# Delta-rule attention in an audio tower: sums over the first 32, 40, 48, 56 steps held as 64x64 states made by TensorE

## The chip, the core and the metric

One core of a Trainium2 chip. The metric is the device time of one execution in microseconds; lower is better. The engines are TensorE (PE; its weight loads are PEld), VectorE (DVE), ScalarE (ACT), GpSimd (POOL) and SyncE (SP), which issues all DMA transfers. The clock that the rows call PEclk is the granted clock of TensorE, as a share of 2.4 GHz.

## What is computed

The input is 64 audio sequences. Each is cut into 158 frames of 128 values (an MDCT, done as a product with a table); then come a layer norm, one attention layer with a delta rule, and a feed-forward layer with 8 routed and 2 shared experts. The attention layer runs over the 64 sequences as its *steps* (S = 64), with the frames as its batch: 8 heads, D = 64, so that each frame and head is one *chain* of 64 steps. Its second half is the part that matters here:

```python
def rec_step(carry, inp):
    R, h = carry
    zt, kt, vt, bt = inp
    qh = softmax(h)
    v_old = einsum('bhij,bhj->bhi', R, kt)
    R = R + (bt * (vt - v_old))[..., :, None] * kt[..., None, :]
    h = zt + einsum('bhij,bhj->bhi', R, qh)
    return (R, h), h
```

The kernel does not carry R. The vectors u_s = b_s (v_s - v_old_s) depend on keys and values alone, so TensorE solves for all of them ahead of the recurrence, by powers of the masked Gram matrix of a chain's keys. What is left is h_t = z_t + sum over s <= t of u_s (k_s . softmax(h_(t-1))): two products of length t+1 for each step and chain, which must be done one step after the other.

## The kernel before

**Tiles.** A tile is two frames (2 x 64 rows on the partitions); there are 80. `tiles_and_recurrence` makes rk (keys), u and z of a tile and stores them in DRAM. TensorE works through `body` (turn_first, three rounds of products, finish_x, read_out, start_x), and nearly every product goes through one of three PSUM banks (`ring`), which ScalarE copies out (`copy_powers`, `copy_x`, `copy_z`, lines L973, L984, L994) before TensorE may take the bank again. VectorE does norms, softmax sums and masks, GpSimd the softmax's last product (`normalise`, L1107) and the norms' roots (`rstd_of`, L1100).

**Recurrence.** 16 tiles hold 256 chains, which is one *pair* of groups (g = 0, 1) with 128 chains each, one chain on each partition; there are 5 pairs. K, U and Z of a pair are loaded into SBUF; the first 8 steps in transfers of their own. A step t of group g has four parts:

- KEY: prod = K[0:t+1] * expo, where expo is the unnormalised softmax of the last h (`key_products`, L193).
- SCORE: VectorE sums each row of prod (`key_scores`, L212).
- VALUE: prod = U rows times their scores (`value_products`, L199), written transposed, so that the sums run over neighbours; ScalarE makes (t+1)//6 of the rows and the row of z (`z_row`, L258, L260).
- STATE: VectorE sums over rows (`state`, L226), then the maximum (L230); ScalarE makes the shift (L270), the exponential with its sum (L273) and h (L277).

From step 8 on (`by_pool`) GpSimd does KEY and VALUE, VectorE before that.

**Order.** Every engine has one queue, written out by hand. `PARTS` lists the parts as KEY g0, KEY g1, SCORE g0, SCORE g1, VALUE g0, VALUE g1, STATE g0, STATE g1, then the next step. `part_weight` gives each part a length, and `position` maps the sum of lengths to the tiles: tile k = 0 of a pair takes steps 0 to 7 (after a quarter of it, `LOAD_PART`), tiles 1 to 15 equal weights of the rest. Inside `body`, `recur(x, k, f, until)` puts the parts between two fractions of a tile at that place of the queue; the tile's own work stands between. The order is only that: nothing waits for a weight or a fraction.

```python
KEY, SCORE, VALUE, STATE = range(4)
PARTS = [(kind, t, g) for t in range(S) for kind in (KEY, SCORE, VALUE, STATE) for g in range(2)]
```

**Stages.** Tiles 0 to 15 run alone; tiles 16 to 79 each beside a sixteenth of pairs 0 to 3; the feed-forward part works in 40 batches of two tiles, the first 16 of them beside pair 4 (`beside_batch`), the other 24 alone. In a batch ScalarE has 40 Gelu operations (L1450).

## Time and profile before

| what | us |
|---|---|
| median of 3 executions (8320.73 to 8330.7) | 8328.26 |
| the profiled execution, its own time | 8330.32 |
| its span, first to last instruction | 8328.5 |
| GpSimd busy in it (64%) | 5326.8 |
| TensorE busy in it (71%) | 5874.8 |
| VectorE, ScalarE busy in it | 4962.5, 4421.4 |

In the timelines, a bracket behind an instruction gives the idle time of its engine just before it and what ended that; "x2" means that two like instructions are merged, and the duration is then of both. In the tables by stretch, the busy time of each engine is followed by its number of instructions. A product is written by its elements on each partition: 128x576 is 9 rows of 64.

### The profile page before, as it was taken

What the parts mean: (1) busy time and instruction counts of PE and PEld (TensorE: products, weight loads), DVE (VectorE), ACT (ScalarE), POOL (GpSimd) and SP (SyncE); (2) the same over time, 40 slices, a digit from 0 to 9 for tenths busy, and PEclk for the clock granted to TensorE, in tenths of its full rate; (3) what the DMA queues carried; (4) which work ended last, traced back from release to release, by engine and by line L of the source; (5) the groups of instructions that cost most, each with busy time, mean ns of one, the idle gap of its engine ahead of it and who ended that gap; (6) DMA issues with size and microseconds to landing.
All of it is one profiled execution on the core that took longest, in us unless ns stands there. A gap on an engine that the chain in (4) does not pass through costs nothing. (4 is left out here: it accounts for less than half of the span.)

```text
span 8328.5 us, 247014 instructions
## 1 busy us (share of the span) xinstructions
PE 5874.8 (71%) x100720; PEld 5072.0 (61%) x100720; DVE 4962.5 (60%) x8175; ACT 4421.4 (53%) x11994; POOL 5326.8 (64%) x1564
## 2 busy tenths in 40 slices
PE   8998766656766666666666666665566666699999
PEld 7777655555655555555555555554455555588888
DVE  3233767766667666667666667665566777722222
ACT  4444655544555444555544555544776665544444
POOL 1000789987789987689987689987467877600000
PEclk9999888778888777888877788777777777799999
DMA  1112100002100002100001100001100000000000
GB/s 29 25 23 82 22 16 19 17 15 77 24 16 18 18 15 64 36 16 18 18 15 50 45 21 18 15 17 49 72 12 15 10 15 10 12 17 18 19 16 13
DMA packets 417695, 213.50 MB, mean 26 GB/s; under 512 B 346762, under 2 KB 406164, under 8 KB 412436
## 3 DMA queue, kind: packets, MB, share of 16 engines
q1 hardware_dynamic: 416660, 198.56, 9.8%
q8 instruction: 789, 12.93, 0.7%
q14 instruction: 246, 2.02, 0.1%
HBM read 104.18 MB, written 94.31 MB: 24 GB/s over the span
## 5 line engine op out<-in xcount | busy, mean ns | idle before, releaser
L193 POOL TENSOR_TENSOR prod<-K,expo 128x576 f32<-128x576 f32 (+43 forms) x560 | 2866.1, 5135 | 604.3 <-ACT expo L273 602.5
L199 POOL TENSOR_TENSOR prod<-U,scores 128x512 f32<-128x512 f32 (+40 forms) x560 | 2128.6, 3865 | 125.5 <-DVE scores L212 125.5
L212 DVE TENSOR_REDUCE scores<-prod 128x1 f32<-128x64 f32 (+46 forms) x640 | 1478.6, 2317 | 1022.3 <-POOL prod L193 1021.9
L226 DVE TENSOR_REDUCE sums<-prod 128x64 f32<-128x128 f32 (+46 forms) x640 | 1523.7, 2381 | 481.1 <-POOL prod L199 266.5
L1396 PE MATMUL ffn_up<-ffn_x2T,ffn_w 128*128 128x256 f32 x3200 | 893.6, 421 | 379.7 <-ACT ffn_hid L1450 379.6
L623 PE MATMUL xps<-X,PQ 64*64 64x64 f32 x20480 | 930.5, 238 | 295.2 <-ACT PQ L977 266.6
L623 PEld LDWEIGHTS xps<-X,PQ 64*64 64x64 f32 x20480 | 819.7, 152 | 399.6 <-issue 399.0
L650 PE MATMUL ring<-PQ 64*64 64x64 f32 x20480 | 924.0, 232 | 193.5 <-ACT kqT L962 182.3
L1450 ACT ACTIVATE ffn_hid<-ffn_up,ffn_b 128x256 f32<-128x256 f32 x1600 | 692.8, 473 | 658.4 <-PE ffn_up L1396 649.6
L258 ACT ACTIVATE prod<-U,scores 128x64 f32<-128x64 f32 x3170 | 853.0, 403 | 329.6 <-DVE scores L212 328.8
L1407 PEld LDWEIGHTS ffn_dn<-ffn_w,ffn_hid 128*128 128x128 f32 x6400 | 906.2, 220 | 104.5 <-ACT ffn_hid L1450 50.6
L1407 PE MATMUL ffn_dn<-ffn_w,ffn_hid 128*128 128x128 f32 x6400 | 910.8, 303 | 63.2 <-ACT ffn_hid L1450 46.6
L646 PE MATMUL ring<-PQ 64*64 64x64 f32 x15360 | 665.2, 225 | 404.9 <-ACT PQ L973 393.7
L650 PEld LDWEIGHTS ring<-PQ 64*64 64x64 f32 x20480 | 812.5, 148 | 202.5 <-issue 202.4
L1396 PEld LDWEIGHTS ffn_up<-ffn_x2T,ffn_w 128*128 128x128 f32 x3200 | 594.8, 207 | 542.8 <-ACT ffn_hid L1450 474.8
L1107 POOL TENSOR_TENSOR soft<-expd,rowinv 128x512 f32<-128x512 f32 x240 | 247.4, 1047 | 918.3 <-DVE rowinv L821 917.8
L646 PEld LDWEIGHTS ring<-PQ 64*64 64x64 f32 x15360 | 573.1, 139 | 423.3 <-issue 421.9
L270 ACT ACTIVATE shift<-minus_max,einv 128x1 f32<-128x1 f32 x630 | 184.9, 294 | 1048.9 <-DVE minus_max L230 1047.9
L973 ACT COPY PQ<-ring 128x512 f32<-128x512 f32 x960 | 548.1, 585 | 280.5 <-PE ring L650 280.3
L1471 POOL TENSOR_TENSOR ffn_rstd<-ffn_vareps,ffn_minus_half 128x2 f32<-128x2 f32 x40 | 27.7, 692 | 1023.9 <-DVE ffn_vareps L1501 1023.0
L984 ACT COPY X<-xps 128x512 f32<-128x512 f32 x960 | 559.5, 585 | 177.0 <-PE xps L623 171.6
L1525 DVE SCALAR_TENSOR_TENSOR ffn_acc<-ffn_dn,ffn_cw,ffn_acc 128x128 f32<-128x128 f32 x800 | 242.2, 343 | 688.1 <-PE ffn_dn L1407 687.6
(116 smaller groups left out, 8420.1 us busy)
## 6 DMA issues: line engine op xcount, KB each, us to landing
rk_scratch<-soft SPq DMA_DIRECT2D x160, 128.0 KB, 2.6
u_scratch<-X SPq DMA_DIRECT2D x160, 128.0 KB, 2.7
z_scratch<-zrow SPq DMA_DIRECT2D x160, 128.0 KB, 2.8
ffn_hs<-h_scratch SPq DMA_DIRECT2D x160, 128.0 KB, 2.8
K<-rk_scratch SPq DMA_DIRECT2D x10, 1792.0 KB, 19.4
U<-u_scratch SPq DMA_DIRECT2D x10, 1792.0 KB, 23.5
Z<-z_scratch SPq DMA_DIRECT2D x10, 1792.0 KB, 27.0
frames<-in_frames SPq DMA_DIRECT2D x80, 96.0 KB, 2.8
```

Of the source, the lines that this page charges most:

```text
L193: eng.tensor_tensor(self.prod[g][:, 0:n, :], self.K[g][:, 0:n, :], self.expo[g][:].unsqueeze(1).to_broadcast([P, n, D]), ALU.mult).then_in ...
L199: eng.tensor_tensor(self.value_rows(g, t, m, n), self.U[g][:, m:n, :], self.scores[g][:, m:n].unsqueeze(2).to_broadcast([P, n - m, D]), AL ...
L212: dve.tensor_reduce(self.scores[g][:, 0:n], self.prod[g][:, 0:n, :], AX_X, ALU.add).then_inc(self.score_ok[g], 1)
L226: dve.tensor_reduce(self.sums[g][:, t % 2, :], self.value_rows(g, t, 0, n + 1).rearrange("p s d -> p d s"), AX_X, ALU.add).then_inc(self.s ...
L258: act.activation(self.value_rows(g, t, row, row + 1).rearrange("p s d -> p (s d)"), self.U[g][:, row, :], ACT.Identity, scale=self.scores[ ...
L623: return pe.matmul(xps[u // 2][w, h, :], Q[u][w, n, :], rhs, start=False, stop=last, skip_group_check=True)
L646: pe.matmul(bank[w, n * S:(n + 1) * S], Q[u][w, n, :], PW[u][w, n, :], start=True, stop=True)
L650: sq = pe.matmul(bank[w, (4 + n) * S:(5 + n) * S], PW[u][w, n, :], Q[u][w, n, :], start=True, stop=True)
L984: act.copy(X[s][:], xps[s][:]).then_inc(x_ok, 1)
L1396: pe.matmul(up[slot][:, 0:T], w1[:, e, f * P:(f + 1) * P], x2T[par][:], start=True, stop=True)\
L1407: last = pe.matmul(dn[e % 2][:, k * IN:(k + 1) * IN], hid[e % 2][:, f, k * P:(k + 1) * P], w2[:, e, f, :], start=(f == 0), stop=(f == FC - 1))
L1450: act.activation(hid[e % 2][:, f, :], up[n % 3][:, 0:T], ACT.Gelu, bias=b1[:, n:n + 1])\
```

## The change

Steps 0 to 31 stay as they are. For the others, the sum over the first L steps (L = 32, 40, 48, 56, the `LEVELS`) is no longer taken over rows: it is the matrix S_L = sum over s < L of k_s u_s^T, 64x64 for each chain, and step t uses the largest L <= t and a *tail* of t - L + 1 steps, 1 to 8, by rows as before.

- TensorE makes the four matrices of each chain at the end of each tile (`make_levels`: 64 products of 64x64), from X[1] (u) and `rkrow`, a copy of the keys that a new DMA from SBUF to SBUF keeps. ScalarE copies each bank out (`copy_level`), and SP stores each in two DMAs to the new DRAM tensor `s_scratch` (`store_levels`), 128 KB each. Reuse of the ring's banks is counted anew (`LEVEL`, `UNUSED`).
- In a step t >= 32 GpSimd's KEY part has two products: keys of the tail times expo, into `tailprod`, and rows 4 to 63 of the state (60 rows of 64) times one element of expo each, written transposed into `prod`. ScalarE makes rows 0 to 3. Its VALUE part is the tail's u rows times their scores, 1 to 8 rows. VectorE's scores are of the tail alone; its sums have 64 + tail + 1 columns in place of t + 2.
- K and U are kept for 32 steps only, as KU; two states (SA, and KU once step 31 is done), two tails and 32 rows of Z take the remaining space. The next level is loaded after each 8 steps (`end_octave`), at the end of the tile in which they were done, and half of Z is reloaded there. At a pair's begin SP also waits until the states are stored.
- `part_weight` has new numbers, so that tiles 1 to 5 now take steps 8 to 31 and tiles 6 to 15 steps 32 to 63, about 3.25 each (before: tiles 1 to 4 and 5 to 15, 3.75 falling to 2.1 each). Some of VectorE's and GpSimd's tile work stands at other fractions.

```diff
+OCTAVE = 8
+OCTAVES = S // OCTAVE
+STATE_FIRST = 32
+LEVELS = tuple(range(STATE_FIRST, S, OCTAVE))
+RESIDENT = STATE_FIRST // OCTAVE
-TURN0, ROUND, KEYS, LAST, TEMP, NORMED, READOUT, RING_USES = 0, 4, 16, 19, 23, 25, 26, 27
-OWN_USES = RING_USES - 4
+TURN0, ROUND, KEYS, LAST, TEMP, NORMED, READOUT, LEVEL, UNUSED, RING_USES = 0, 4, 16, 19, 23, 25, 26, 27, 31, 33
+OWN_USES = UNUSED - 4
...
-    return (1.0, 1.0, 1.0, 6.0)[kind] + (t + 1) * ((0.35, 1.0, 0.35, 1.0)[kind] if t >= 8 else 1.0) * 0.6
+    return 0.5 + 0.03 * t if t < POOL_FIRST else 0.35 + 0.065 * (t + 1) if t < STATE_FIRST else 2.3
...
+def state_form(t):
+    return t >= STATE_FIRST
+def tail(t):
+    return (t - STATE_FIRST) % OCTAVE + 1
+def columns(t):
+    return D + tail(t) + 1 if state_form(t) else t + 2
+ACT_STATE_ROWS = 4
...
-        self.K = [sb(f"K{g}", [P, S, D]) for g in range(2)]
-        self.U = [sb(f"U{g}", [P, S, D]) for g in range(2)]
-        self.Z = [sb(f"Z{g}", [P, S, D]) for g in range(2)]
-        self.prod = [sb(f"prod{g}", [P, S + 1, D]) for g in range(2)]
+        self.KU = [sb(f"KU{g}", [P, 2, STATE_FIRST, D]) for g in range(2)]
+        self.SA = [sb(f"SA{g}", [P, D, D]) for g in range(2)]
+        self.tailKU = [sb(f"tailKU{g}", [P, 2, 2, OCTAVE, D]) for g in range(2)]
+        self.Z = [sb(f"Z{g}", [P, STATE_FIRST, D]) for g in range(2)]
+        self.prod = [sb(f"prod{g}", [P, (D + OCTAVE + 1) * D]) for g in range(2)]
+        self.tailprod = [sb(f"tailprod{g}", [P, OCTAVE, D]) for g in range(2)]
         self.expo = [sb(f"expo{g}", [P, D]) for g in range(2)]
...
+        for g in range(2):
+            sp.wait_ge(self.h_ok[g], S * x + OCTAVE * (m + 1))
             sp.sem_inc(self.held, 1)
+            sp.dma_start(self.chains(self.h_d, x, g, OCTAVE * m, OCTAVE),
+                         self.Z[g][:, rows, :].rearrange("p t d -> p (t d)")).then_inc(self.h_out[g], 16)
+            n = m + 2 - RESIDENT
+            if 1 <= n < len(LEVELS):
+                self.load_state(sp, x, g, n)
+            if 2 <= n < len(LEVELS):
+                self.load_tail(sp, x, g, n)
+        if m < RESIDENT:
+            for g in range(2):
+                sp.wait_ge(self.h_out[g], 16 * (OCTAVES * x + m + 1))
+                sp.sem_inc(self.held, 1)
+                sp.dma_start(self.Z[g][:, rows, :].rearrange("p t d -> p (t d)"),
+                             self.chains(self.z_d, x, g, OCTAVE * (m + RESIDENT), OCTAVE))\
+                    .then_inc(self.octave_in[g][m], 16)
...
+    def state_products(self, pool, x, t, g):
+        n, m = tail(t), ACT_STATE_ROWS
+        pool.wait_ge(self.hexp_ok[g], (S - 1) * x + t)
+        pool.tensor_tensor(self.tailprod[g][:, 0:n, :], self.tail_of(g, t, 0),
+                           self.expo[g][:].unsqueeze(1).to_broadcast([P, n, D]), ALU.mult).then_inc(self.kprod_ok[g], 1)
+        pool.tensor_tensor(self.value_columns(g, t, m, D), self.state_of(g, t)[:, m:D, :],
+                           self.expo[g][:, m:D].unsqueeze(2).to_broadcast([P, D - m, D]), ALU.mult)
+    def tail_products(self, pool, x, t, g):
+        n = tail(t)
+        pool.wait_ge(self.score_ok[g], S * x + t + 1)
+        pool.tensor_tensor(self.value_columns(g, t, D, D + n), self.tail_of(g, t, 1),
+                           self.scores[g][:, 0:n].unsqueeze(2).to_broadcast([P, n, D]), ALU.mult)\
             .then_inc(self.uprod_ok[g], 1)
...
             elif kind == STATE:
                 self.next_state(act, x, t, g)
     def on_pool(self, pool, x, parts):
...
         if t:
             act.wait_ge(self.hexp_ok[g], (S - 1) * x + t)
...
-                else:
-                    self.value_products(pool, x, t, g)
...
-def tiles_and_recurrence(nc, recurrence, frames_d, mdct_d, wslow_d, gamma_d, beta_d, masks_d, res_d, rk_d, u_d, z_d):
+            if kind == KEY and state_form(t):
+                if tail(t) == 1:
+                    pool.wait_ge(self.octave_in[g][LEVELS.index(t)], 64 * (x + 1))
+                self.state_products(pool, x, t, g)
+            elif kind == KEY and by_pool(t):
+                if t == POOL_FIRST:
+                    pool.wait_ge(self.loaded[1], 96 * (x + 1))
+                self.key_products(pool, x, t, g)
+            elif kind == VALUE and by_pool(t):
```

At the end of a tile, and in the order of GpSimd's queue:

```diff
+            def keep_rk(j):
+                if not (isinstance(j, int) and j == 0):
+                    sp.wait_ge(ring_full, OWN_USES * j)
+                    sp.sem_inc(held, 1)
+                sp.dma_start(rkrow[:], soft[:, 2, :]).then_inc(rkrow_in, 16)
+            def store_levels(i):
+                for n in range(len(LEVELS)):
+                    sp.wait_ge(ring_read, OWN_USES * i + own(LEVEL + n) + 1)
+                    sp.sem_inc(held, 1)
+                    for w in range(2):
+                        sp.dma_start(s_d.rearrange("n (j w) h e d -> n w j e h d", w=2)[n, w, bass.ds(i, 1), :, :, :]
+                                     .rearrange("j e h d -> (j e) h d"), level[n][w * S:(w + 1) * S, :, :])\
+                            .then_inc(s_out, 16)
...
+                store_levels(i)
                 if k is not None:
-                    recurrence.store_h(sp, x, steps_done(position(k, 0.0)), steps_done(position(k, 1.0)))
+                    recurrence.end_octaves(sp, x, steps_done(position(k, 0.0)), steps_done(position(k, 1.0)))
...
+                pe.wait_ge(rkrow_in, 16 * (i + 1))
+                pe.wait_ge(x_ok, 12 * i + 12)
+                for n, t in enumerate(LEVELS):
+                    bank = take_ring(i, LEVEL + n)
+                    pe.sem_inc(held_pe, 1)
+                    for h in range(H):
+                        for w in range(2):
+                            rows = slice(w * S, w * S + t)
+                            last = pe.matmul(bank[CHAINS[w], h * D:(h + 1) * D], rkrow[rows, h * D:(h + 1) * D],
+                                             X[1][rows, h, :], start=True, stop=True)
+                    last.then_inc(ring_full, 1)
...
                     start_x(rest)
+                make_levels(i)
             schedule(pe, prologue, body, lambda x: None)
...
-                recur(x, k, 0.975, 1.000)
+                for n in range(len(LEVELS)):
+                    recur(x, k, 0.975 + 0.005 * n, 0.980 + 0.005 * n)
+                    copy_level(i, n)
+                recur(x, k, 0.995, 1.000)
...
-                recur(x, k, 0.00, 0.42)
+                recur(x, k, 0.00, 0.49)
                 if rest is not None:
                     normalise(rest, 0)
-                recur(x, k, 0.42, 0.46)
+                recur(x, k, 0.49, 0.53)
                 if rest is not None:
                     normalise(rest, 1)
-                recur(x, k, 0.46, 0.50)
-                if rest is not None:
-                    normalise(rest, 2)
-                recur(x, k, 0.50, 0.56)
+                recur(x, k, 0.53, 0.56)
                 if ln is not None:
                     rstd_of(ln, 0)
-                recur(x, k, 0.56, 0.60)
+                recur(x, k, 0.56, 0.58)
+                if rest is not None:
+                    normalise(rest, 2)
+                recur(x, k, 0.58, 0.70)
                 if ln is not None:
                     rstd_of(ln, 1)
-                recur(x, k, 0.60, 1.00)
+                recur(x, k, 0.70, 1.00)
```

In GpSimd's queue, steps 48 and 49 of pair 3 and the KEY parts of step 50 stood so before (prod is the products' buffer, K, U and expo as above; x2 is g0, then g1):

```order
L193 TENSOR_TENSOR prod<-K,expo 128x3136 x2
L199 TENSOR_TENSOR prod<-U,scores 128x41x64 x2
L193 TENSOR_TENSOR prod<-K,expo 128x3200 x2
L199 TENSOR_TENSOR prod<-U,scores 128x42x64 x2
L193 TENSOR_TENSOR prod<-K,expo 128x3264 x2
```

Now the VALUE parts of step 60 of pair 3 and steps 61 and 62, with tails of 5, 6 and 7 rows (tailKU; KU holds the state here, in every other octave SA does):

```order
L291 TENSOR_TENSOR prod<-tailKU,scores 128x5x64 x2
L283 TENSOR_TENSOR tailprod<-tailKU,expo 128x384
L285 TENSOR_TENSOR prod<-KU,expo 128x60x64
L283 TENSOR_TENSOR tailprod<-tailKU,expo 128x384
L285 TENSOR_TENSOR prod<-KU,expo 128x60x64
L291 TENSOR_TENSOR prod<-tailKU,scores 128x6x64 x2
L283 TENSOR_TENSOR tailprod<-tailKU,expo 128x448
L285 TENSOR_TENSOR prod<-KU,expo 128x60x64
L283 TENSOR_TENSOR tailprod<-tailKU,expo 128x448
L285 TENSOR_TENSOR prod<-KU,expo 128x60x64
L291 TENSOR_TENSOR prod<-tailKU,scores 128x7x64 x2
```

The longest product now stands in KEY, and the VALUE parts at the end of a step are short. Behind them the next row is the KEY of the next step, which needs its exponential.

In TensorE's queue, the end of the body of tile 0 before:

```order
L685 MATMUL ring<-X,PQ 64x64 x32
L571 MATMUL ab<-rkT 64x64 x16
L528 MATMUL ring<-masks,normed 128x128
L623 MATMUL xps<-T,PQ 64x64 x32
L699 MATMUL ring<-X,AT 64x64 x16
L617 MATMUL xps<-values,masks 128x512 x2
```

and now:

```order
L824 MATMUL ring<-X,PQ 64x64 x32
L710 MATMUL ab<-rkT 64x64 x16
L667 MATMUL ring<-masks,normed 128x128
L762 MATMUL xps<-T,PQ 64x64 x32
L838 MATMUL ring<-X,AT 64x64 x16
L756 MATMUL xps<-values,masks 128x512 x2
L851 MATMUL ring<-X,rkrow 64x64 x64
```

The 64 products of the levels stand behind the start of the next tile's sums (xps) and ahead of its first turns.

## Rows read from the trace of the kernel before

**Rows 1.** Windows by stage: length, busy time (instructions) of each engine, PEclk, DMA share, GB/s.
```profile
0.00:803.00 803.00, 720.41 (x18303) 617.21 (x18304) 242.19 (x732) 377.12 (x746) 71.80 (x91) 0.97 0.15 28
...
2059.00:3314.00 1255.00, 825.33 (x17931) 707.39 (x17925) 860.21 (x1224) 653.26 (x1987) 1058.75 (x304) 0.80 0.11 28
...
5838.00:7268.00 1430.00, 864.42 (x4421) 738.58 (x4419) 1011.17 (x1371) 928.75 (x2218) 1008.80 (x240) 0.76 0.06 19
7268.00:8328.00 1060.00, 1001.94 (x6582) 902.19 (x6582) 282.42 (x1217) 509.68 (x1099) 15.88 (x23) 0.96 0.07 17
```

**Rows 2.** Timeline of POOL, steps 61 and 62, pair 1: start, duration, instruction, [idle <-releaser].
```profile
3193.63 17.13 POOL L193 TENSOR_TENSOR prod<-K,expo 128x3968 f32<-128x3968 f32 x2
3210.72 12.34 POOL L199 TENSOR_TENSOR prod<-U,scores 128x3328 f32<-128x3328 f32 x2
3223.76 8.74 POOL L193 TENSOR_TENSOR prod<-K,expo 128x4032 f32<-128x4032 f32 x1 [0.69 <-ACT expo L273]
```

**Rows 3.** Timeline of DVE in the same stretch.
```profile
3210.79 4.29 DVE L212 TENSOR_REDUCE scores<-prod 128x62 f32<-128x3968 f32 x1 [4.28 <-POOL prod L193]
...
3218.19 4.34 DVE L226 TENSOR_REDUCE sums<-prod 128x64 f32<-128x4032 f32 x1
```

**Rows 4.** Windows: steps 8-31 and 32-63, in pair 1, then in pair 4 (columns of Rows 1).
```profile
2121.00:2430.50 309.50, 210.01 (x4387) 178.12 (x4387) 211.16 (x357) 178.75 (x562) 265.95 (x116) 0.80 0.10 20
2430.50:3291.00 860.50, 561.28 (x12329) 482.03 (x12331) 596.60 (x714) 432.89 (x1304) 787.91 (x183) 0.81 0.09 17
5876.70:6280.50 403.80, 248.50 (x1206) 210.95 (x1206) 235.71 (x410) 302.38 (x676) 254.39 (x101) 0.76 0.06 15
6280.50:7255.00 974.50, 607.42 (x3182) 521.39 (x3182) 730.85 (x843) 603.43 (x1461) 754.41 (x139) 0.77 0.05 12
```

**Rows 5.** Windows of line L193 alone, steps 32-63 of pair 1.
```profile
2430.50:3291.00 860.50, 0.00 (x0) 431.82 (x64) 0.81 0.09 17
```

**Rows 6.** Windows of line L199 alone, the same stretch.
```profile
2430.50:3291.00 860.50, 0.00 (x0) 315.50 (x64) 0.81 0.09 17
```

**Rows 7.** Timeline of POOL, pair 1: single products of several sizes.
```profile
2120.95 1.40 POOL L193 TENSOR_TENSOR prod<-K,expo 128x576 f32<-128x576 f32 x1 [22.66 <-ACT expo L273]
...
2124.12 1.13 POOL L199 TENSOR_TENSOR prod<-U,scores 128x512 f32<-128x512 f32 x1
...
2273.19 3.38 POOL L199 TENSOR_TENSOR prod<-U,scores 128x1280 f32<-128x1280 f32 x1
...
2861.45 5.93 POOL L199 TENSOR_TENSOR prod<-U,scores 128x2752 f32<-128x2752 f32 x1
...
3278.06 12.80 POOL L199 TENSOR_TENSOR prod<-U,scores 128x3456 f32<-128x3456 f32 x2
```

**Rows 8.** Instructions of lines L212 and L226: duration in ns min/median/max.
```profile
L212 DVE TENSOR_REDUCE scores<-prod x640: 208/2322/4421, 803.4 to 7242.5; 128x1 f32<-128x64 f32 x5, 128x3 f32<-128x192 f32 x5, 128x5 f32<-128x320 f32 x5, 128x7 f32<-128x448 f32 x5
L226 DVE TENSOR_REDUCE sums<-prod x640: 275/2376/4486, 804.1 to 7264.1; 128x64 f32<-128x128 f32 x5, 128x64 f32<-128x256 f32 x5, 128x64 f32<-128x384 f32 x5, 128x64 f32<-128x512 f32 x5
```

**Rows 9.** Timeline of ACT, pair 4: a table load ahead of the exponential.
```profile
6425.74 1.28 ACT L273 ACT_TABLE_LOAD   x1
```

**Rows 10.** Windows: one tile of the first stage.
```profile
550.00:597.00 47.00, 43.39 (x1121) 37.57 (x1119) 13.99 (x42) 22.48 (x45) 4.15 (x5) 0.96 0.13 23
```

**Rows 11.** Timeline of ACT at the end of that tile.
```profile
597.11 0.59 ACT L994 COPY zrow<-ring 128x512 f32<-128x512 f32 x1 [1.55 <-PE ring L699]
```

**Rows 12.** Timeline of PE: a group of sixteen 64x64 products.
```profile
2301.56 0.66 PE L650 MATMUL ring<-PQ 64*64 64x64 f32 x16
```

**Rows 13.** Timeline of the DMA queue on SP where pair 1 begins.
```profile
2042.54 1.59 SPq L490 DMA_DIRECT2D z_scratch<-zrow  x2
2048.62 0.36 SPq L178 DMA_DIRECT2D K<-rk_scratch  x1
```

**Rows 14.** Timeline of DVE at the same place.
```profile
2058.72 0.11 DVE L204 MEMSET expo<- 128x64 f32 x1 [7.40 <-DMA Z<-z_scratch]
```

**Rows 15.** Windows: the second tile beside pair 0, steps 8 to 15.
```profile
867.00:941.00 74.00, 53.50 (x1119) 46.05 (x1117) 51.65 (x110) 47.93 (x151) 61.91 (x40) 0.77 0.11 22
```

More of the change, by code:

```diff
@@ L138, in __init__ @@
         self.loaded = [sem(f"loaded{c}") for c in range(2)]
-        self.h_out = sem("h_out")
+        self.octave_in = [[sem(f"octave_in{g}_{n}") for n in range(len(LEVELS))] for g in range(2)]
+        self.h_out = two("h_out")
         self.start_ok = two("start_ok")
@@ L349, in tiles_and_recurrence @@
         zrow = sb("zrow", [P, HD])
+        rkrow = sb("rkrow", [P, HD])
+        level = [sb(f"level{n}", [P, H, D]) for n in range(len(LEVELS))]
         ab = [ps(f"ab{n}", [P, 512]) for n in range(3)]
@@ L1295, in body @@
                     done = steps_done(batch_position(i, 1.0))
[L1296 removed]
+                    recurrence.end_octaves(sp, PAIRS - 1, before, done)
                 store(i, par)
             def stored():
[L1300 to L1301 removed]
+                for g in range(2):
+                    sp.wait_ge(recurrence.h_out[g], 16 * OCTAVES * PAIRS)
+                    sp.sem_inc(held, 1)
             schedule(sp, prologue, body, stored)
```

192 lines of the change are left out of this document (121 added, 71 removed).

## Prediction

> **What bounds the kernel now.** I read the tables by stretch first. They show four stages [rows 1]: 16 tiles alone (803 us), four pairs of the recurrence beside 64 tiles (1255 us each, 5035 in all), the last pair beside 16 batches (1430), 24 batches alone (1060). The change touches the first three. In the first stage TensorE is busy 43.4 us of a tile's 47 [rows 10]: the tile's own chain is the bound, so whatever is put into it costs time. In the second, GpSimd has the most work, 1059 of 1255 us, and TensorE has slack. The reader should see in the stretches of steps 8 to 31 and 32 to 63 [rows 4] that these take 309.5 and 860.5 us, and that in the latter GpSimd's two recurrence products are 431.8 + 315.5 = 747.3 us [rows 5, 6], its tile work 787.9 - 747.3 = 40.6, and its waits 860.5 - 787.9 = 72.6.
>
> The timelines say why it hardly waits. GpSimd runs K0 K1 V0 V1 (KEY and VALUE parts of both groups), and K0 of the next step needs g0's exponential, which hangs on V0 alone. So VectorE's sums and ScalarE's exponential run while GpSimd does V1. For step 62 the sums of g0 end at 3222.53 [rows 3] and the next K0 starts at 3223.76, 1.23 us later, after an idle time of only 0.69 [rows 2]. V1 (about 6.2 us) covers sums (4.34) plus 1.23. **This cover is what the change takes away**: V1 becomes a product of 1 to 8 rows, and nothing else stands behind it.
>
> **A step in the new form, by GpSimd's queue.** A key product is 1.40 us for 9 rows [rows 7] and 8.74 for 63 [rows 2]: 0.18 + 0.136 a row, so the tail's (4.5 rows on average) takes 0.79. Value products are 1.13 for 8 rows and 12.80/2 = 6.40 for 54 [rows 7], a line of 0.21 + 0.115 a row: 0.73 for the tail. The product with the state is of the same form as a value product (one operand repeated along a row, output with a stride), 60 rows. The trace has none so long; its price by row goes with the stride of the output, t + 2 elements: 0.119 for 54 rows at stride 65, 5.93/43 = 0.138 at 52, 3.38/20 = 0.169 at 24 [rows 7]. The average of all in steps 32 to 63 is 315.5 us over 2614 rows, 0.121 [rows 6]. The strides will be 66 to 73. I take 7.4 us (0.123), nearest to the average and to stride 65; the ends are 7.1 and 8.3, and 10.1 at the worst.
>
> VectorE's sums take 0.275 us for 2 columns and 4.486 for 65 [rows 8], so 4.79 for 69.5; its scores fall from some 3.4 us to 0.45 and are hidden by the 7.4 of the state. Then
>
> K0 + K1 + V0 + (start of sums) + sums + exponential = 2 x (0.79 + 7.4) + 0.73 + 0.03 + 4.79 + 1.23 = 23.16 us,
>
> in which GpSimd idles some 5.3 us behind V1. Over 32 steps that is 741 us a pair, against 747.3 of products now. GpSimd's own products fall to 32 x 17.84 = 571 us, but **nearly all that it saves, 176, comes back as a wait**, since its queue has no other work to put there.
>
> **Second stage, by pair.**
> - Steps 32 to 63. Before, 860.5 - 747.3 = 113 us over 11 tiles are not products: 3.7 us of tile work and 6.6 of waits for late engines in each tile. Now they take 9.85 tiles. Of the tile work about 3/8 falls into the new idle time (the share of the parts' order behind V1), which leaves 2.3. Of the waits I take off 1.1, since scores can no longer be late. 741 + 9.85 x 7.8 = 818: **-42.5**.
> - Steps 8 to 31. The same products, spread over 5.3 tiles in place of 4. The products are 265.9 less the tile work, 251 us; of the waits, 43.6, some 12 are steps in which V1 is short even now. So each tile costs 3.7 + 7.9 = 11.6 us [rows 4], and 1.3 tiles more are **+15**, 324 us in all or 61 a tile.
> - The head. VectorE waits 7.40 us for the pair's first loads [rows 14]; they are issued 6.1 us after the last store of z begins [rows 13]. Now eight stores and the copy of keys stand in between, each about 0.7 to 0.8 us of SP's queue (1.59 for two [rows 13]), and the load waits until they have landed: **+8**. The levels at the end of that tile: **+3**.
>
> Sum -16.5, four times: **-66**.
>
> **First stage.** Each tile gets 64 products of 64x64 behind the last start of sums. Sixteen take 0.66 us in the trace and overlap to about 0.5 [rows 12]: 2.0 us, and the next tile's first turn waits until ScalarE has copied the last bank, 0.59 [rows 11] and two handovers, 1.2 in all. Four copies (2.4 us) run beside. 3.2 us a tile (2.0 to 4.5), 16 times: **+51** (32 to 72). The stores, 1 MB a tile, are off the path: DMA is busy 0.13 of the time [rows 10]. So are the loads of later states. They are issued at the end of tiles 6, 8 and 11 and first needed in tiles 8, 11 and 13, over 70 us later. SP waits there for h to land before it reloads z, with the next tile's frames behind it; these are needed only after that tile's second round of products. The extra copies cost nothing beside the recurrence, where a tile takes 77 us; without that cover they would be 3.2 again.
>
> **Third stage.** The exponential needs a table load there, 1.28 us [rows 9]: a step is 24.4 us, 782 for 32. Before, 974.5 us [rows 4] were 788 of products and this load, and 187 over 11.9 batches, 15.7 each; now 10.2 batches at 13.5, so 920: -54. Steps 8 to 31 had 403.8 - 251 - 12 - 31 = 110 us of such waits in 4.1 batches, 27 each, and get 1.2 batches more: +32. **-22**. The fourth stage is unchanged.
>
> **The sum**: -66 + 51 - 22 = -37 on the profiled execution's own 8330.3, so 8293; that execution is 2 us above the median of 8328.3, so I predict **8291 us**, slightly faster. About 0.2% (17 us) is what a measurement can tell from no change.
>
> **A rule weighed.** Key products take 431.8 us for 3104 rows [rows 5], 139 ns for 64 elements, value products 121 [rows 6]. The Trainium skill, GPSIMD Engine Reference, section 3.1 (Elementwise), gives about 2.6 cycles an element to a product of two tensors. At 1.2 GHz that is an estimate of 139 ns a row, which the key products agree with and the value products beat. By it the state's product would be 8.3 us and the time the first rival's.
>
> **Rivals.**
> 1. *The state's product costs more, and the kernel is slower.* Place: the second instruction of each KEY part, 64 in a pair, all of them on the path. At 0.138 a row it is 8.3 us, 0.9 more: +58 a pair, five times +288: **8579**. It decides from 0.125 a row on, where the gain of 37 is gone. For: the rows at strides 52 and 24. Against: at 65, the nearest stride, it is 0.119. Chance 0.18.
> 2. *The lighter queues run on time.* VectorE loses 3 us a step, and ScalarE makes 4 columns in place of 5 to 10 rows; if that removes all waits for late engines from steps 32 to 63, it saves 5.5 x 9.85 = 54 a pair, four times, and half of the 138 in the third stage: **8005**. For: VectorE is busy 597 of 860 us. Against: the new chain has no slack either, so any lateness shows. Chance 0.22.
> 3. *The tile becomes the bound in tiles 1 to 5.* Its own 50.2 us, plus ScalarE's recurrence work (178.8 - 4 x 22.5 = 89 for 24 steps, 3.7 a step [rows 4, 10]), gives 67 for 4.5 steps; with VectorE's in its place 79. At 72 in place of 61: 11 x 5.3 x 4 = +233: **8524**. For: the tile with steps 8 to 15 took 74 us with GpSimd busy 61.9 [rows 15], as 47 + 25 of ScalarE would say. Against: GpSimd's own short steps explain it as well. Chance 0.18.
>
> The forecast case, 8200 to 8380, has 0.42: 0.28 of it faster, 0.09 the same, 0.05 slower. With rival 2 and a little for favourable mixtures of the others, faster is 0.52, the same 0.09, slower 0.39. The range takes in half of rival 2 and most of rivals 1 and 3: 8070 to 8560.
>
> **What would show it.** In the profile of the changed kernel: state products near 7.4 us; GpSimd idle about 5 us before the first tail product of each step, released by ScalarE's exponential; sums near 4.8; first-stage tiles near 50.2; GpSimd's busy time down by some 900 us while the span hardly moves; steps 32 to 63 near 818, steps 8 to 31 near 324. It is wrong if the idle time is missing (another order than I read), if the product is off 7.1 to 8.3, or if the waits in each tile change by more than 2 us.

## The result, and the profile after

The changed kernel takes 8199.99 us (median of 4 runs, 8195.17 to 8205.8) against 8329.48 of the kernel before: a ratio of 0.9847, 95% interval 0.9829 to 0.9864. It is 130 us faster, 1.5%, where 37 were forecast. The profiled execution took 8201.63 us, its span 8199.8.

The windows by stage of the changed kernel answer to [rows 1], with the same columns. The boundaries are again the first scores of pairs 0, 1, 2, 4 and the end of pair 4.

```profile
0.00:916.00 916.00, 807.82 (x20512) 701.11 (x20512) 242.63 (x731) 414.93 (x811) 72.49 (x91) 0.95 0.26 48
2132.00:3348.00 1216.00, 871.86 (x19989) 755.50 (x19986) 756.11 (x1218) 632.03 (x1818) 854.62 (x368) 0.83 0.25 60
5791.00:7139.00 1348.00, 835.02 (x4422) 712.93 (x4420) 839.04 (x1375) 862.37 (x1982) 802.46 (x304) 0.77 0.10 32
7139.00:8199.00 1060.00, 1002.39 (x6582) 903.77 (x6582) 282.02 (x1217) 509.74 (x1099) 15.86 (x23) 0.96 0.07 17
```

The first stage is 113 us longer, pair 1 is 39 shorter (the four pairs together 160), the third stage 82 shorter. GpSimd's work in a pair falls from 1059 to 855 us, and the pair shortens by a fifth of that. The windows of steps 8 to 31 and 32 to 63, in pair 1 and then in pair 4, answer to [rows 4]:

```profile
2200.00:2535.00 335.00, 269.61 (x6638) 234.09 (x6637) 229.04 (x408) 218.69 (x647) 269.71 (x121) 0.92 0.26 52
2535.00:3320.00 785.00, 544.15 (x12099) 470.96 (x12099) 481.09 (x671) 370.78 (x1050) 580.60 (x242) 0.80 0.22 51
...
5829.00:6263.00 434.00, 298.37 (x1589) 257.33 (x1590) 247.68 (x477) 329.70 (x742) 255.42 (x102) 0.81 0.07 19
6263.00:7139.00 876.00, 534.38 (x2830) 454.32 (x2828) 559.96 (x805) 512.56 (x1169) 547.04 (x202) 0.77 0.09 30
```

The windows with 785 and 876 run to the end of the pair's last sums. Measured in that way those of the kernel before are 865 and 988, so steps 32 to 63 save 80 us in a pair beside tiles and 112 in the last.

**A step in the new form.** The timeline of GpSimd in a step of pair 1 in which nothing else comes between (start, duration, instruction, and in brackets the idle time before it with its releaser):

```profile
2682.44 1.14 POOL L283 TENSOR_TENSOR tailprod<-tailKU,expo 128x448 f32<-128x448 f32 x1 [6.02 <-ACT expo L377]
2683.54 7.18 POOL L285 TENSOR_TENSOR prod<-SA,expo 128x3840 f32<-128x3840 f32 x1
2690.58 1.14 POOL L283 TENSOR_TENSOR tailprod<-tailKU,expo 128x448 f32<-128x448 f32 x1
2691.67 7.20 POOL L285 TENSOR_TENSOR prod<-SA,expo 128x3840 f32<-128x3840 f32 x1
2698.74 1.90 POOL L291 TENSOR_TENSOR prod<-tailKU,scores 128x448 f32<-128x448 f32 x2
2705.95 1.27 POOL L283 TENSOR_TENSOR tailprod<-tailKU,expo 128x512 f32<-128x512 f32 x1 [5.31 <-ACT expo L377]
```

and of VectorE there:

```profile
2699.77 4.95 DVE L318 TENSOR_REDUCE sums<-prod 128x64 f32<-128x4608 f32 x1 [2.61 <-POOL prod L291]
```

These rows are the step of the forecast: two tails and two states, two short products together (1.90 us), then 5.31 us in which GpSimd has nothing, while VectorE sums and ScalarE takes the exponential. From one K0 to the next it is 23.51 us (2705.95 - 2682.44), with tails of 7 rows. The costliest groups of instructions of GpSimd in steps 32 to 63 of pair 1 (busy time, mean ns of one, idle time before):

```profile
L285 POOL TENSOR_TENSOR prod<-KU,expo 128x3840 f32<-128x3840 f32 x32 | 229.6, 7175 | 0.0
L285 POOL TENSOR_TENSOR prod<-SA,expo 128x3840 f32<-128x3840 f32 x32 | 229.1, 7158 | 0.0
L283 POOL TENSOR_TENSOR tailprod<-tailKU,expo 128x64 f32<-128x64 f32 (+7 forms) x64 | 51.0, 798 | 199.2 <-ACT expo L377 199.2
L291 POOL TENSOR_TENSOR prod<-tailKU,scores 128x64 f32<-128x64 f32 (+7 forms) x64 | 43.9, 728 | 0.0
```

So a state's product is 7.17 us, 119 ns a row, and the wait that takes the place of V1's cover is there: 199.2 us in a pair.

### The profile page after: what moved, and what is told of

Its sections match the earlier page's. It is cut to its first block and busy times, and to the rows that moved or that the text cites. A ratio compares the mean times of both kernels' runs of the same rounds, so it can differ in the third digit from the quotient of the medians.

```text
span 8199.8 us, 270532 instructions
## 1 busy us (share of the span) xinstructions
PE 6123.8 (75%) x110960; PEld 5336.7 (65%) x110960; DVE 4374.4 (53%) x8175; ACT 4305.7 (53%) x11142; POOL 4305.6 (53%) x1884
## 5 line engine op out<-in xcount | busy, mean ns | idle before, releaser
L318 DVE TENSOR_REDUCE sums<-prod 128x64 f32<-128x4288 f32 (+31 forms) x640 | 1949.1, 3046 | 657.8 <-POOL prod L291 304.5
L285 POOL TENSOR_TENSOR prod<-KU,expo 128x3840 f32<-128x3840 f32 x160 | 1147.3, 7171 | 0.0
L285 POOL TENSOR_TENSOR prod<-SA,expo 128x3840 f32<-128x3840 f32 x160 | 1145.8, 7162 | 0.0
L762 PE MATMUL xps<-X,PQ 64*64 64x64 f32 x20480 | 947.2, 240 | 263.2 <-ACT PQ L1130 196.4
L270 POOL TENSOR_TENSOR prod<-KU,expo 128x576 f32<-128x576 f32 (+11 forms) x240 | 708.2, 2963 | 534.2 <-ACT expo L377 533.2
L283 POOL TENSOR_TENSOR tailprod<-tailKU,expo 128x64 f32<-128x64 f32 (+7 forms) x320 | 255.7, 799 | 1095.0 <-ACT expo L377 1095.0
```

Of the source, the lines that this page charges most:

```text
L270: eng.tensor_tensor(self.key_rows(g, n), self.KU[g][:, 0, 0:n, :], self.expo[g][:].unsqueeze(1).to_broadcast([P, n, D]), ALU.mult).then_in ...
L283: pool.tensor_tensor(self.tailprod[g][:, 0:n, :], self.tail_of(g, t, 0), self.expo[g][:].unsqueeze(1).to_broadcast([P, n, D]), ALU.mult).t ...
L285: pool.tensor_tensor(self.value_columns(g, t, m, D), self.state_of(g, t)[:, m:D, :], self.expo[g][:, m:D].unsqueeze(2).to_broadcast([P, D ...
L318: dve.tensor_reduce(self.sums[g][:, t % 2, :], self.value_columns(g, t, 0, columns(t)).rearrange("p s d -> p d s"), AX_X, ALU.add).then_in ...
L762: return pe.matmul(xps[u // 2][w, h, :], Q[u][w, n, :], rhs, start=False, stop=last, skip_group_check=True)
```

## Two experiments that fix the cause: the states without the places, the places without the states

The diff does two things in the second stage. It brings the states, and it moves tile work of VectorE and GpSimd to other fractions of a tile. The prediction gave the second no price. These runs tell the two apart. In all experiments the time of before, measured on the same chip in the same job, is 8331 to 8332 us, 2 more than beside the changed kernel; differences to the changed kernel are across jobs and not better than that. Between the profiled executions a stage varies too: the last row of z of the first stage lands at 890 us in the changed kernel and at 895 and 898 in b2 and b3, whose code is the same up to there.

**States alone** (run a2): the changed kernel, with its VectorE and GpSimd bodies as they were. The new part weights stay with the states. The beginning of GpSimd's body (VectorE's goes back likewise):

```
             def body(i, rest, ln, x, k):
-                recur(x, k, 0.00, 0.49)
+                recur(x, k, 0.00, 0.42)
                 if rest is not None:
                     normalise(rest, 0)
-                recur(x, k, 0.49, 0.53)
+                recur(x, k, 0.42, 0.46)
                 if rest is not None:
                     normalise(rest, 1)
...
```

> The changed kernel with the tile work of VectorE and GpSimd back at the fractions of the kernel before, weights as changed. If the fewer delays of late engines (5.5 us a tile in steps 32 to 63 where 7.8 was forecast) come from these places, the delays go back up by 1 to 3 us in each of 64 tiles: 60 to 200 us slower than the changed kernel, ratio to before 0.992 to 1.01. If they come from the lighter queues of VectorE and ScalarE alone, it stays within 40 us of the changed kernel: 0.98 to 0.99.

Measured: 8308.7 us (8300.13 to 8314.69), ratio 0.997 (0.9957 to 0.9982).

**Places alone** (run b1): the kernel before, with the changed kernel's bodies of these two engines.

> The kernel before, with the tile work of VectorE and GpSimd put at the changed kernel's places in each tile (nothing of the states). Theory A: the places belong to the shape of the new steps, and help only a chain without cover; in the kernel before V1 covers a late piece, so the time stays within 0.3% of before (8305 to 8355). Rival B: the places are better whatever the form of the steps, worth some 27 us a pair as in the run with the old places: 8220 (ratio 0.987), and then the states by themselves bring only some 20 us.

Measured: 8128.62 us (8128.02 to 8132.7), ratio 0.9758 (0.9742 to 0.9775): faster than the changed kernel itself. Theory A fell, and rival B was too small. The stages of the four kernels, from first score to first score as above (us):

| stage | before | places alone | states alone | both |
|---|---|---|---|---|
| first | 803 | 806 | 915 | 917 |
| second (four pairs) | 5035 | 4829 | 4982 | 4875 |
| third | 1430 | 1431 | 1350 | 1348 |
| fourth | 1060 | 1060 | 1061 | 1060 |

The places bring 206 us to the second stage of the kernel before, and 107 to that with the states; the other stages move by 3 us at most. The states by themselves give +111, -53 and -80: **-22**. Of the 130 us of the result, then, 107 are the move of tile work and 22 the states, if the states are put in first. In the other order the places bring 203 (8331 to 8129), and the states on top of them **cost 71** (8129 to 8200): the two overlap, and the fastest of the four kernels has no states.

Why the places help stands in the waits of GpSimd in steps 32 to 63 of pair 1, in the kernel before (us in total, times, longest):

```profile
POOL soft L1107 <- DVE rowinv L821: 34.0, 10, 6.0
POOL prod L193 <- ACT expo L273: 22.3, 11, 4.2
POOL rstd L1100 <- DVE vareps L767: 16.6, 7, 4.2
```

with the new places and no states:

```profile
POOL prod L193 <- ACT expo L273: 30.5, 15, 4.2
```

and with the states at the old places:

```profile
POOL tailprod L283 <- ACT expo L377: 172.5, 25, 14.1
POOL soft L1270 <- DVE rowinv L974: 24.5, 4, 11.1
POOL rstd L1262 <- DVE vareps L920: 24.0, 8, 9.4
POOL prod L291 <- DVE scores L304: 0.9, 1, 0.9
```

GpSimd, the engine with the most work, stood 50.6 us in these steps in front of softmax rows and variances that VectorE had not made yet, because its queue reached these small products a few steps too early. Later places remove both rows. Without states the sum of waits falls from 72.9 to 30.5, 42.4 us, and the stretch by 43.5 (864.8 to 821.3). With states it falls from 221.9 to 199.2 (in the changed kernel only the wait for the exponential is left), 22.7 us, and the stretch by 24 (808.5 to 784.8): both rows go, 48.5 us, but the wait for the exponential grows by 26.7, so more than half of it ended in idle time that the new steps have anyway.

**One edit of the places** (run c1). The kernel before, with only GpSimd's three normalisations moved (0.42, 0.46, 0.50 to 0.49, 0.53, 0.58), and nothing of VectorE.

> The kernel before with one edit: GpSimd's three normalisations of the softmax stand at 0.49, 0.53 and 0.58 of a tile in place of 0.42, 0.46 and 0.50 (nothing of VectorE moved, the two roots at their old places). In the trace of before GpSimd waits there 34.0 us a pair, in steps 32 to 63, for VectorE's inverse row sums, and 16.6 us at the roots. Theory A (the gain of the places is GpSimd's own early waits, and it comes from the normalisations): 34/50.6 of the 203 us: 8195 (8165 to 8230). Rival B (the moves on VectorE bring it, GpSimd's waits only move elsewhere): 8290 to 8335.

Measured: 8191.22 us (8188.89 to 8196.45), ratio 0.983 (0.9815 to 0.9845). Theory A holds to 4 us. The waits in the same stretch of that kernel:

```profile
POOL prod L193 <- ACT expo L273: 29.1, 15, 4.2
POOL rstd L1100 <- DVE vareps L767: 10.3, 7, 3.1
POOL soft L1107 <- DVE rowinv L821: 3.3, 1, 3.3
```

Their sum is 42.7 us, 30.2 less than in the kernel before, and the stretch is 30.3 shorter (864.8 to 834.5). Three moved products, then, are worth 140 us in the kernel before, more than the whole change brought.

## Experiments on the cover and on ScalarE's share

**Is GpSimd's idle time behind V1 free?** (run c4) Four products of 6 rows on a buffer of their own stand behind V1 in each step from 32 on:

```
                 (self.tail_products if state_form(t) else self.value_products)(pool, x, t, g)
+                if g == 1 and state_form(t):
+                    row = self.idle[:, 6:7, :].to_broadcast([P, 6, D])
+                    for n in range(4):
...
+                        pool.tensor_tensor(self.idle[:, 0:6, :], row, row, ALU.mult).then_inc(self.idle_ok, 1)
```

> The changed kernel with four more products of 6 rows each by GpSimd behind V1 in each of the steps from 32 on (some 4 us, on a buffer that nothing reads), 160 steps in all. Theory A (GpSimd stands idle there, 199 us in 32 waits in steps 32 to 63 of a pair, some 5.2 us in a step without other delays): hidden but for what is over, 8200 to 8240. Rival B (the idle time is not where the steps' order puts it, or the tiles' work needs it): 4 us x 160 = 640 on top, 8600 to 8850.

Measured: 8225.35 us (8209.16 to 8225.38), 25 us above the changed kernel. In pair 1 the added products and the wait that is left are

```profile
L412 POOL TENSOR_TENSOR idle<-idle 128x384 f32<-128x384 f32 x128 | 106.5, 832 | 7.5
L285 POOL TENSOR_TENSOR tailprod<-tailKU,expo 128x64 f32<-128x64 f32 (+7 forms) x64 | 51.4, 803 | 92.0 <-ACT expo L379 92.0
```

so 106.5 us of work, 533 in five pairs, cost 25, and the wait for the exponential fell from 199.2 to 92.0. Theory A holds. The idle time is real, and GpSimd could do more there.

**More columns by ScalarE** (run b3): `ACT_STATE_ROWS = 12` in place of 4.

> The changed kernel with ScalarE making 12 of the state's 64 columns in place of 4. Theory A (steps 32 to 63 hang on GpSimd's two state products, 0.119 us a row each): 8 rows x 2 groups x 0.119 = 1.9 us off each of the 32 steps, 61 us a pair and as much in the last: 8200 less 305, so 7895, as long as ScalarE (8 more copies of about 0.29, 4.6 us a step) is in time. Rival B (ScalarE's queue, with the tile's copies and both exponentials, takes the place of GpSimd): no gain, 8200 to 8400.

Measured: 8325.54 us (8317.86 to 8332.73), no different from before (ratio 0.9983 to 1.0002), 126 above the changed kernel. Theory A fell. The window of steps 32 to 63, pair 1, and its wait:

```profile
2560.10:3364.90 804.80, 552.27 (x12100) 475.65 (x12098) 481.20 (x671) 488.37 (x1562) 521.11 (x242) 0.80 0.21 50
```

```profile
POOL tailprod L283 <- ACT expo L377: 272.1, 33, 17.2
```

GpSimd's work fell by 60 us as wanted (581 to 521), ScalarE's rose by 118 (371 to 488), and the wait for its exponential by 73. ScalarE is busy only 61% of that stretch (488.37 of 804.80), but its queue is in order, so an exponential behind eight more columns and the tile's copies comes late. That is read from the wait and from the order of the queue; no run isolates it. Between the profiled executions, 131 us apart, 79 are in the second stage, 43 in the third, and 8 in the first, where the edit has no part.

## Experiments on the levels

**In a tile of the first stage** the timeline of TensorE shows the levels and what follows them:

```profile
620.30 4.09 PE L851 MATMUL ring<-X,rkrow 32*64 32x64 f32 x128
627.99 3.68 PE L799 MATMUL ring<-masks,PQ 64*64 64x64 f32 x64 [3.60 <-issue]
```

and that of ScalarE the copies:

```profile
621.49 0.58 ACT L1153 COPY level<-ring 128x512 f32<-128x512 f32 x1 [2.41 <-PE ring L851]
622.57 0.58 ACT L1153 COPY level<-ring 128x512 f32<-128x512 f32 x1 [0.49 <-PE ring L851]
623.50 0.58 ACT L1153 COPY level<-ring 128x512 f32<-128x512 f32 x1 [0.35 <-PE ring L851]
624.44 0.58 ACT L1153 COPY level<-ring 128x512 f32<-128x512 f32 x1 [0.35 <-PE ring L851]
```

The 64 products are 128 instructions, 4.09 us; each product of these types is two in this trace. TensorE then stands 3.60 us ahead of the next tile's first turn, and that turn takes 3.68 us; in the kernel before the same place looks so:

```profile
600.95 2.52 PE L660 MATMUL ring<-masks,PQ 64*64 64x64 f32 x64 [1.96 <-issue]
```

The windows of the pause and of the turn in the changed kernel say why the turn is slower (the number behind POOL's is PEclk, the granted clock):

```profile
620.00:625.00 5.00, 4.39 (x129) 3.89 (x128) 0.00 (x0) 2.32 (x4) 0.00 (x0) 1.00 0.38 60
625.00:628.00 3.00, 0.01 (x2) 0.04 (x2) 0.00 (x0) 0.02 (x1) 0.00 (x0) 0.87 0.51 130
628.00:632.00 4.00, 4.00 (x66) 3.88 (x67) 0.00 (x0) 1.42 (x4) 0.00 (x0) 0.50 0.91 150
```

After the pause TensorE is granted 0.50 of its clock, the level of 1.2 GHz, for the whole turn. Behind the shorter pause of the kernel before, the turn's window had more:

```profile
601.00:603.50 2.50, 2.50 (x65) 2.38 (x65) 0.00 (x0) 1.12 (x3) 0.00 (x0) 0.78 0.23 53
```

One tile is not all of them. Over the 14 tile ends from 130 us on, the pause averages 1.94 us before and 3.55 now, the turn 2.49 and 3.49. A turn at full clock takes 2.08 us: six of 14 did so before, none now, and nine take 3.68. Per tile that is 3.9 us of products, 1.6 of pause and 1.0 of slower clock, 6.5 of the 7.0 us by which these tiles are longer (47.0 to 54.0).

What fills the pause stays open. The profile names nothing that TensorE waits for ("issue"), and the last copy, which the forecast made the reason for the handover, had ended at 625.02, 2.97 us ahead of the turn; it is 2.8 to 3.1 us in all 14, and was 2.8 to 3.5 in the kernel before.

**Levels ahead of the next tile's first turns** (run a3):

```
     read_out(i)
+    make_levels(i)
     if rest is not None:
         start_x(rest)
-    make_levels(i)
```

> TensorE makes the levels ahead of the start of the next tile's sums. In the first stage a tile takes 6.6 us more than before: 3.9 for 128 product instructions (64 products of two instructions each, where I had counted 64), 1.6 of waiting ahead of the next tile's first turn and 1.1 in the turns. Theory: the last two are the copy of the last bank, which the 2 us of the sums' start can cover; a tile of the first stage falls from 53.8 to about 51.5, the stage by 30 to 45 us, and 0 to 3 us in each later tile: 30 to 150 us less than the changed kernel. Rival: the wait is fetching of instructions behind the loop's branch and stays: within 15 us.

Measured: 8162.97 us (8157.1 to 8169.77), ratio 0.98 (0.9783 to 0.9816): 37 us less, at the lower end of what the theory gave. The last row of z of the first stage comes 17 us sooner, the rest is spread over the pairs. In the 14 tile ends the pause now averages 2.66 us and the turn 2.57, and eight turns take 2.08: most of the clock's share is back, and half of the longer pause. The products themselves now wait for a copied bank, 0.72 us in the tile at 608 us.

**Each level product made twice** (run a4), with the same outputs:

> Each of the 64 level products is made twice into the same place (output unchanged), so TensorE has 128 product instructions more a tile. Theory: alone they are on the path, 3.9 us a tile, 16 tiles, plus 62 us to the first stage; beside the recurrence TensorE is busy 0.72 of the time and they are mostly hidden, 0 to 1.5 us a tile: 62 to 160 us slower than the changed kernel. Rival: TensorE's chain is the bound beside the recurrence too: 3.9 us in all 80 tiles, 310 us slower.

Measured: 8489.49 us (8477.14 to 8499.42), ratio 1.0184 (1.0167 to 1.0201): +289, of which 61 in the 16 tiles of the first stage and some 57 in each of the four pairs. So the rival came nearer (310 us slower) than the theory (62 to 160): the second copy costs time in every tile. Where ScalarE waits for the levels in steps 8 to 63 of pair 1, in the changed kernel:

```profile
ACT level L1153 <- PE ring L851: 41.6, 50, 4.1
```

and with the products doubled:

```profile
ACT level L1155 <- PE ring L852: 101.2, 59, 6.1
```

**Levels cut short** (run c2): `for h in range(1)` in place of `range(H)`, so that the states of seven of the eight heads are not made.

> The changed kernel with 2 of the 16 products of each level (those of head 0); the others are left out, so that the states of the other heads are not the reference's. Copies, stores and loads stay. Theory A (the levels' TensorE time is on the path in all 80 tiles, as the run with doubled levels says: 289 us for 3.6 us a tile): 7/8 of it comes back, 8200 - 250 = 7950 (7920 to 7990). Rival B (the first copy of the levels is hidden beside the recurrence, only the doubling showed): the first stage alone, 16 x 3.4 = 54, gives 8145.

Measured: 8079.36 us (8075.52 to 8085.29), 121 less than the changed kernel: 41 in the first stage, 21 a pair. Neither theory is right. The products do cost time beside the recurrence, but seven eighths of them only 1.3 us a tile, where a second copy of all costs 3.6. That below some length the four copies by ScalarE, which stay in this run, and the handovers bound the tile's end is argued, not shown.

## Experiments on the order of a step

**Group by group from step 32 on** (run a1):

```
-PARTS = [(kind, t, g) for t in range(S) for kind in (KEY, SCORE, VALUE, STATE) for g in range(2)]
+PARTS = [(kind, t, g) for t in range(STATE_FIRST) for kind in (KEY, SCORE, VALUE, STATE) for g in range(2)]
+PARTS += [(kind, t, g) for t in range(STATE_FIRST, S) for g in range(2) for kind in (KEY, SCORE, VALUE, STATE)]
```

> From step 32 on the parts stand as KEY, SCORE, VALUE, STATE of g0, then of g1, so GpSimd runs K0 V0 K1 V1 and the sums and exponential of one group run beside the long product of the other. The theory that the wait behind the last short product (some 5 us a step) is what the saved GpSimd work turned into: a step falls from 22.7 us to GpSimd's 2 x (0.80 + 7.17 + 0.72) = 17.4, steps 32 to 63 from 785 us a pair to 560 plus about 6 us of delays a tile, at least the 54 us of ten tiles, so 600 to 660; in the last pair from 876 to 650 to 750. In all 500 to 800 us less than the changed kernel: a ratio to the kernel before of 0.89 to 0.93. The rival, that these steps are bound by TensorE's and ScalarE's tile work or by GpSimd's own rate: within 100 us of the changed kernel, 0.97 to 0.985.

Measured: 8079.22 us (8067.09 to 8084.27), ratio 0.9692 (0.9676 to 0.9708): 121 us less than the changed kernel, far from what was expected. The exponential now has the other group's products as its cover, and that wait nearly goes, but another comes. GpSimd's waits in steps 32 to 63 of pair 1:

```profile
POOL prod L292 <- DVE scores L305: 143.9, 34, 11.9
POOL tailprod L284 <- ACT expo L378: 9.4, 5, 4.6
```

Steps 32 to 63 take 740 us in pair 1, against 785, but 924 against 876 in the last pair.

**With ScalarE's columns ahead of its exponential** (run b2), the order of the parts is

```
+PARTS = [(kind, t, g) for t in range(STATE_FIRST) for kind in (KEY, SCORE, VALUE, STATE) for g in range(2)]
+PARTS += [(KEY, STATE_FIRST, 0)]
+for t in range(STATE_FIRST, S):
+    for g in range(2):
+        PARTS += [(SCORE, t, g), (VALUE, t, g)]
+        if (t, g) != (S - 1, 1):
+            PARTS += [(KEY, t + g, 1 - g)]
+        PARTS += [(STATE, t, g)]
```

> Group by group from step 32 on, but ScalarE's four columns of the next group stand ahead of its exponential of this one (order K0, then for each group SCORE VALUE, KEY of the next group, STATE); GpSimd's and VectorE's orders are those of the run with groups apart. Theory A (queue order): the lost time there came from ScalarE's columns and the z row that stand behind an exponential which waits for VectorE; now some 1 to 2 us a step are saved: 8079 less 4 x 32 to 4 x 64, so 7820 to 7950. Rival B (VectorE's queue, the scores of one group behind the sums of the other and behind tile work, is what makes GpSimd wait): 8040 to 8090.

Measured: 7810.22 us (7804.67 to 7819.62), ratio 0.9378 (0.9363 to 0.9394), 269 less than a1, a little more than theory A's range. In pair 1 steps 32 to 63 take

```profile
2443.00:3129.00 686.00, 520.71 (x12113) 450.85 (x12107) 480.79 (x673) 368.31 (x1052) 585.11 (x242) 0.87 0.25 58
```

with the same work on GpSimd, VectorE and ScalarE as in the changed kernel (and TensorE at a higher clock). That is 55 us a pair less than in a1, and GpSimd's wait for scores falls from 143.9 to

```profile
POOL prod L298 <- DVE scores L311: 80.5, 32, 11.2
```

The order of the recurrence's own parts is that of a1 on GpSimd and VectorE. But the fractions of a tile count along `PARTS`, and this edit reorders `PARTS`: in these steps 94 of VectorE's 415 tile instructions stand one STATE part earlier than in a1, and 13 of GpSimd's 50 one KEY part later. After b1 and c1 such moves can't be put at nothing. How much of the 269 us is ScalarE's four copies of some 0.3 us, and how much these moves, no run tells apart.

**Joined** (run b4): b2, a3 and `ACT_STATE_ROWS = 10`.

> Joined: groups apart with the early columns, the levels ahead of the next tile's first turns, and 10 columns by ScalarE. If the gains add: 8079 - 37 for the levels, less 0 to 130 for the early columns, less 6 rows x 2 x 0.119 x 32 x 5 = 229 for the columns: 7690 to 7815. If ScalarE becomes the bound of the steps: above 8000.

Measured: 7741.17 us (7729.22 to 7754.02), ratio 0.9297 (0.9281 to 0.9312). The time is in the expected range, but by other parts: the early columns gave 269 and not 130 at most. The levels give their 20 us in the first stage; the columns, for which 229 were expected, give at most 6 to 14 us a pair in steps 32 to 63, and 5 in the last.

**VectorE's scores ahead too** (run c3): as b4 with 8 columns, and SCORE moved to stand behind the next group's KEY.

> As the joined run, with 8 columns by ScalarE and VectorE's scores of the next group ahead of its sums of this one (order: VALUE, KEY and SCORE of the next group, STATE). In the joined run GpSimd waits 110 us a pair for scores that stand behind the other group's sums and behind tile work. Theory A: these waits go, and the sums, 1.3 us later, are still in time behind the 8.7 us of the other group's products: 40 to 100 us less a pair, so 7741 - 160 to 400: 7340 to 7580. Rival B (each tile's own chain over VectorE and ScalarE has become the bound, 64 to 70 us, and takes the place of these waits): 7700 to 7790.

Measured: 7665.02 us (7662.53 to 7685.31), ratio 0.92 (0.9188 to 0.9213), the fastest version and faster than both kernels of the case. The gain, 76 us (44 between the two profiled executions), is that of neither theory. GpSimd's wait for scores, 109.6 us in pair 1 of b4, is gone without rest, but the one for the exponential went from 20.5 to

```profile
POOL tailprod L290 <- ACT expo L384: 110.3, 38, 9.0
```

The wait moved from one side of VectorE's queue to the other. By the order of the queue, the sums now stand behind the scores of the other group and the tile's own work; the run has two edits (8 columns in place of 10 as well) and does not isolate this.

## Why the prediction was off, by its steps

**The step that failed: an edit without a price.** "The change part by part" has no term for the new fractions in the bodies of VectorE and GpSimd. It took the 6.6 us of waits in a tile as "waits for late engines" of the recurrence. They were not: 50.6 of the 72.6 us were GpSimd's own tile products standing too early, and that is what the diff moves. The rows of GpSimd's waits for that stretch, by line, would have said so before any run; the argument used only their sum. This is 107 of the 130 us (203 where no states are). Runs a2, b1 and c1 show it.

**The states by themselves** came out at -22 where the sum said -37, which is luck: the first stage is 60 us worse than forecast, the second 13 worse, the third 58 better.

- Second stage, -66 forecast, -53 measured with the old places. Steps 32 to 63 save 56 us a pair there. The step has the mechanism of the forecast (idle time in 32 places, 199.2 us; c4 shows that it is free), with a base of 22.7 us against 23.16, since the state's product is 7.17 us and not 7.4. Everything over the base is about 78 us in a2 (808.5 less 4.4, so that the stretch ends as in the forecast, less 32 x 22.7) against the forecast's 9.85 x 7.8 = 77; with the new places it is about 54. Steps 8 to 31 were mis-sized: +30 in a2 (+25 in the changed kernel), not +15. c2 finds 7 of these 15 in the levels' products; the others stay open. So was the change of pair: 11 were forecast for it; in pair 1 of a2 the steps 0 to 7 take 8 us more and the time from a pair's last sums to the next pair's first score 10 more (18.5 to 28.7).
- First stage, +51 forecast, +111 measured: up to 7.0 us a tile instead of 3.2. The term was taken from sixteen instructions in 0.66 us [rows 12] as if they were sixteen products; they are eight. The products take 4 us, not 2; the handover, 1.2 by the forecast, takes 1.6, and not by the copy that it was put down to; the clock behind it, 1.0, had no term. Nor had the loads of pair 0: from the last row of z to the first score it takes 12 us more than before (14.7 to 26.6).
- "The extra copies cost nothing beside the recurrence, where a tile takes 77 us": the levels are not free there. Seven eighths of their products cost 1.3 us in each of the 64 tiles (c2), a second copy of them 3.6 (a4). ScalarE's copies wait for them, and the recurrence's exponentials stand behind these in its queue. What ScalarE's copies cost by themselves no run shows.
- Third stage, -22 forecast, -80 measured. Steps 8 to 31 came as forecast (+32 in a2, +30 in the changed kernel, against +32). Steps 32 to 63 saved 112 and not 54. In the kernel before GpSimd's waits there are

```profile
POOL prod L193 <- ACT expo L273: 133.8, 35, 10.0
POOL prod L199 <- DVE scores L212: 89.0, 20, 8.5
```

and in the changed one

```profile
POOL tailprod L283 <- ACT expo L377: 294.2, 33, 14.6
POOL prod L291 <- DVE scores L304: 24.3, 7, 4.2
```

The forecast took these waits together as 15.7 us a batch and kept 13.5. But 89.0 us of them are for scores, up to 4.4 us long on VectorE, behind batch work; scores of 1 to 8 rows take 0.7 at most and are late far less. That they are the cause is read from these rows; no run isolates it.

**The rivals.** Rival 1, a dearer product, fell: at strides of 66 to 73 elements a row costs 116 to 124 ns. By the Trainium skill, GPSIMD Engine Reference, section 3.1 (Elementwise), a product of two tensors takes about 2.6 cycles an element, which gives an estimate of 139 ns for a row of 64 and 8.3 us for the 60 rows. The trace has 7.17, and the measurement decides. Rival 2, that lighter queues run on time, happened in part in the third stage (the 65 us of scores above) and not beside tiles (a2: 78 against 77). Rival 3, the tile as the bound in tiles 1 to 5, did not come: steps 8 to 31 take 335 us, 63 a tile, not 72.

**What held:** the order of a step, V1's cover and its price (the loss of most of GpSimd's saving: some 200 us less work a pair, and 13 us less time where the places stay, 39 with the new ones), and the sign. That the sign held owes more to the places than to the argument: on the new places the states alone cost time.

## What to carry to other kernels

List every edit of a diff with a price, also those that only move small work to another place in an in-order queue, and read the waits of the busiest engine by line, not as a sum: three moved products were worth more than a whole new algorithm, and two changes that take away the same idle time do not add. When a change makes the work behind a critical product short, ask which other work can stand there; here the order of the two groups, ScalarE's four small copies ahead of its exponential, and what both moved of the tile's work, brought 390 us on work that stayed the same. An edit to a list by which other work is placed moves that work too. Before taking a cost from a group in a trace, count how many instructions one operation of the source makes.

## What was new about the hardware

- In the changed kernel GpSimd's product with one operand repeated along a row takes 7.43 us (median of 40) for 60 rows of 64 at an output stride of 66 elements, 6.96 at 67, and 7.1 to 7.2 from 68 to 73. So the price by row differs by 7% between neighbouring strides, and does not rise with the stride.
- GpSimd's product in which both operands are one repeated row (6 rows of 64) takes 0.832 us (c4), where a key product of 6 rows, whose one operand is streamed, takes 1.00 (the changed kernel).
- In the first stage a pause of TensorE at a tile's end can cost more than itself. Behind 3.40 to 3.73 us (the changed kernel) none of 14 turns of 64 instructions had the full granted clock, and nine had 0.50 and took 3.68 us in place of 2.08. Behind 1.47 to 2.20 us (the kernel before) six of 14 took 2.08 and the others 2.52 to 3.01; with the levels moved (a3), behind 1.06 to 3.20 us, eight took 2.08.
